# Plain fp32 products in place of three rounded ones, in a transformer block with windowed attention and experts

**Profiler page.** How to read it: one execution, slowest core, us unless ns; L and a number is a source line. 1 busy time by engine, 2 the same in 40 slices (tenths; PEclk the granted TensorE clock), 3 DMA queues, 4 the chain that set the end, 5 groups by cost and what they waited for, 6 DMA issues and landing times.

```text
span 528.1 us, 9827 instructions
## 1 busy us (share of the span) xinstructions
PE 463.4 (88%) x3295; PEld 385.8 (73%) x3297; DVE 385.5 (73%) x530; ACT 291.9 (55%) x768; POOL 320.2 (61%) x226
## 2 busy tenths in 40 slices
PE   2786589999999998998999998977699999999995
PEld 0674478877877887887887877856587777877874
DVE  2999987897897897897897897755555434454443
ACT  3663376656756656756656656475474444444441
POOL 2345676796796796796796797710134455445531
PEclk9979679999999999999999999999779999999999
DMA  8910330150150150150150120160021322332311
GB/s 256 313 57 1 74 110 2 27 161 0 27 158 0 26 158 0 25 159 0 23 160 0 23 53 2 27 187 2 26 71 48 123 81 97 104 87 88 104 50 40
DMA packets 17320, 38.95 MB, mean 74 GB/s; under 512 B 2384, under 2 KB 8656, under 8 KB 16784
## 3 DMA queue, kind: packets, MB, share of 16 engines
q1 hardware_dynamic: 17040, 38.26, 25.0%
q10 hardware_dynamic: 256, 0.39, 0.3%
HBM read 29.73 MB, written 1.05 MB: 58 GB/s over the span
## 4 chain that ended last, share of the span: by engine, by line
PE 46%; DVE 23%; POOL 14%; issue 10%; ACT 3%; DMA 2%; DVEq 1%; POOLq 0%; SPq 0%; ACTq 0%
PE bank L1108 29%; PE bank L1339 8%; POOL rot_b L419 5%; POOL rot_b L416 5%; DVE k_t L819 4%; DVE rot_a L812 3%; DVE q_t L819 3%; POOL w_lo L272 3%; DVE probs L949 2%; PE bank L1324 2%; POOL wo_lo L406 2%; PE bank L1239 2%; DMA lora_raw<-in_lora_pairs 2%; DVE w_raw L796 2%; PE bank L1248 1%
## 5 line engine op out<-in xcount | busy, mean ns | idle before, releaser
L1108 PE MATMUL bank<-hi_t,w_hi 128*128 128x512 f32 x240 | 102.1, 426 | 15.4 <-POOL w_lo L272 5.5
L416 POOL TENSOR_TENSOR rot_b<-qk_raw,sin_sb 64x512 f32<-64x512 f32 x60 | 90.0, 1499 | 29.9 <-DVE k_t L819 16.4
L1108 PE MATMUL bank<-lo_t,w_hi 128*128 128x512 f32 x240 | 97.5, 406 | 0.0
L1108 PE MATMUL bank<-hi_t,w_lo 128*128 128x512 f32 x240 | 97.1, 405 | 0.0
L419 POOL TENSOR_TENSOR rot_b<-qk_raw,sin_sb 64x512 f32<-64x512 f32 x60 | 93.0, 1550 | 4.7
L473 POOL TENSOR_TENSOR w_lo<-w_raw,w_hi 128x640 fp32r<-128x640 f32 x28 | 44.0, 1573 | 79.9 <-ACT w_hi L631 79.7
L655 ACT ACTIVATE probs<-probs,neg_max 128x128 f32<-128x128 f32 x128 | 49.7, 393 | 54.6 <-DVE neg_max L952 54.6
L812 DVE TENSOR_TENSOR rot_a<-qk_raw,cos_sb 128x512 f32<-128x512 f32 x64 | 78.0, 1228 | 1.4
L1108 PEld LDWEIGHTS bank<-hi_t,w_hi 128*128 128x128 f32 x240 | 47.4, 197 | 29.9 <-issue 15.1
L563 ACT ACTIVATE qk_raw<-bank 128x512 f32<-128x512 f32 x64 | 38.1, 595 | 31.8 <-PE bank L1108 23.2
L1108 PEld LDWEIGHTS bank<-hi_t,w_lo 128*128 128x128 f32 x240 | 47.1, 196 | 10.9
(11 more groups left out here) (152 smaller groups left out, 1229.7 us busy)
## 6 DMA issues: line engine op xcount, KB each, us to landing
w_raw<-in_w_up SPq DMA_DIRECT2D x28, 320.0 KB, 2.9
w_raw<-in_w_qkv SPq DMA_DIRECT2D x8, 768.0 KB, 6.9
v_off<-v_sb SPq DMA_DIRECT2D x8, 512.0 KB, 6.0
v_off<-v_sb SPq DMA_DIRECT2D x8, 448.0 KB, 4.0
wo_raw<-in_w_down SPq DMA_DIRECT2D x28, 128.0 KB, 2.0
lora_raw<-in_lora_pairs SPq DMA_DIRECT2D x9, 384.0 KB, 5.4
wo_raw<-in_w_o SPq DMA_DIRECT2D x8, 256.0 KB, 6.2
x_sb<-in_x SPq DMA_DIRECT2D x1, 1024.0 KB, 7.6
```

The lines of the kernel that those rows point to most:

```text
L416: pool.tensor_tensor(out=rot_b[0:64, i % 2], in0=qk_raw[64:128, i % 4], in1=sin_sb[64:128, cols], op=ALU.mult).then_inc(rot_b_half, 1)
L1108: last = pe.matmul(dst, lhs(a, at), rhs(b, at), start=n == 1, stop=n == 3 * len(contraction), **more)
```

**Timings so far.**

| what | value |
|---|---|
| time, median of 3 runs | 530.14 us (528.26 to 530.6) |
| span of the profiled execution | 528.1 us |
| mean granted clock of TensorE | 0.964 |
| TensorE busy | 463.4 us (88%) |
| VectorE busy | 385.5 us (73%) |
| GpSimd busy | 320.2 us (61%) |
| ScalarE busy | 291.9 us (55%) |
| TensorE's share of the chain that ended last | 46% |
| VectorE's and GpSimd's shares of that chain | 23% and 14% |

**Reference program.**

```python
mod = (_silu(L0_c) @ L0_wmod).reshape(L0_c.shape[0], 6, 1, -1)
...
h = _layernorm(x, axis=-1) * (1 + ca) + sa
x = x + ga * _L0_attn_ref(h, ...)
h = _layernorm(x, axis=-1) * (1 + cb) + sb
x = x + gb * _L0_ffn_ref(h, ...)
...
# attention
h = x * jax.lax.rsqrt(jnp.mean(x * x, axis=-1, keepdims=True) + EPS) * norm_w
Q = _lora_proj(h, wq, qA, qB, lora_scale)      # h @ Wb.T + h @ A.T @ Bm.T * scale
K = _lora_proj(h, wk, kA, kB, lora_scale)
V = _lora_proj(h, wv, vA, vB, lora_scale)
...
Q = _apply_rope(Q, cos, sin)
K = _apply_rope(K, cos, sin)
valid = (j <= i) & (j >= i - WIN + 1)
attn = jax.nn.softmax(scores + mask[None, None], axis=-1)
out = jnp.einsum('bhqk,bhkd->bhqd', attn, V)
out = _lora_proj(out, wo, oA, oB, lora_scale)
return residual + out
...
# experts
topk_w, topk_idx = jax.lax.top_k(jax.nn.softmax(x @ gate_w.T), K)
y_all = jnp.einsum('eti,eih->eth', jax.nn.silu(h) * g, w2)
y = jnp.sum(y_sel * topk_w[..., None], axis=1)
shared = jax.nn.silu(x @ sw1) * (x @ sw3) @ sw2
```

**Change tried.** Each group of three rounded products becomes one fp32 product that reads the loaded weights and the unrounded activations. The LoRA and gate products become fp32 as well, over all 128 partitions, with zeros below the rows in use. The roundings go (`split_lora_hi`, `split_lora_lo`, `hi_of_weights`, `lo_of_weights`, `hi_of_wo`, `lo_of_wo`, `lo_of_h`, `hi_of_z`, `lo_of_z`, `hi_of_up`, `lo_of_up`, `hi_of_down`, `lo_of_down`, `hi`, `lo`, and the kinds `GH`, `PH`, `GR`, `XL`, `GL`, `PL`, `GT`, `U`, `ZL` of the lists). The expert weights get buffers of their own, four chunks deep, that are loaded early; a pair's weights are loaded once the projections that read the buffer are done; the LoRA weights are loaded without copies and in two buffers.

```diff
-            def three(dst, lhs, rhs, contraction, **more):
-                n = 0
+            def whole(dst, lhs, rhs, contraction):
                 for at in contraction:
-                    for a, b in ((0, 0), (0, 1), (1, 0)):
-                        n += 1
-                        last = pe.matmul(dst, lhs(a, at), rhs(b, at), start=n == 1,
-                                         stop=n == 3 * len(contraction), **more)
+                    last = pe.matmul(dst, lhs(at), rhs(at), start=at == contraction[0],
+                                     stop=at == contraction[-1])
                 return last
...
-                three(of[0], lambda a, k: w_parts[a][:, slot, k, col:col + 128],
-                      lambda b, k: t_parts[b][:, k, half * 512:half * 512 + 512], range(KD)) \
+                whole(of[0], lambda k: w_raw[:, slot, k, col:col + 128],
+                       lambda k: h_t[:, k, half * 512:half * 512 + 512], range(KD)) \
                     .then_inc(filled, 1)
...
-                    last = pe.matmul(of[0][:, k * 256:k * 256 + 256],
-                                     lora_c[:, m * 256 + k * 128:m * 256 + k * 128 + 128],
-                                     lora_p[:, m * 256:m * 256 + 256], start=True, stop=True)
+                    last = whole(of[0][:, k * 256:k * 256 + 256],
+                                  lambda _: lora_c[:, at + k * 128:at + k * 128 + 128],
+                                  lambda _: lora_p[:, part, at:at + 256], range(1))
...
                 for m in range(2):
-                    last = three(bank[2 + 2 * slot + m][:, :],
...
+                    last = whole(bank[2 + 2 * (s % 2) + m][:, :],
+                                  lambda k: up_sb[:, s, m * 256 + k * 128:m * 256 + k * 128 + 128],
+                                  lambda k: h2_t[:, k, cols], range(KD))
...
-                return pe.matmul(bank[6 + slot][:, :], w_hi[0:GK, slot, 0, 512:UPW],
-                                 gate_t[:, half], start=True, stop=True)
+                cols = slice(half * 512, half * 512 + 512)
+                whole(bank[6 + s % 2][:, :], lambda _: up_sb[:, s, 512:UPW],
+                       lambda _: gate_t[:, cols], range(1)).then_inc(gated, 1)
...
                 for b in range(4):
-                    dst = bank[b // 2][:, (b % 2) * 256:(b % 2) * 256 + 256]
-                    for a, w in ((0, 0), (0, 1), (1, 0)):
-                        last = pe.matmul(dst, o_parts[a][:, slot, b * 128:b * 128 + 128],
-                                         wo_parts[w][:, slot, 0], start=False, stop=True,
-                                         skip_group_check=True)
+                    last = pe.matmul(bank[b // 2][:, (b % 2) * 256:(b % 2) * 256 + 256],
+                                     probs[:, s % 2, b * 128:b * 128 + 128], down_sb[:, s],
+                                     start=False, stop=True, skip_group_check=True)
                 last.then_inc(down_done, 1)
...
                 if "G" in kinds:
-                    sp.wait_ge(lora_lo, p + 3)
-                    load_lora(p + 3)
-                    sp.wait_ge(w_lo_done, p * 3 + 3)
+
+                    sp.wait_ge(filled, p * FILLS + FILLS_AHEAD)
                     load_pair(p + 2, slot)
-                    sp.wait_ge(wo_lo_done, p + 1)
-                    load_wo(p + 2, slot)
+                    load_lora(p + 3, 1 - slot)
                 if "V" in kinds:
 
                     _, kept, _, value, _ = fill(p, at["V", 3])
                     sp.wait_ge(kept, value)
                     move_values(1 - slot)
+                if "G" in kinds:
+                    sp.wait_ge(w_ready, p * 4 + 4)
+                    load_wo(p + 2, slot)
...
-                        act.activation(o_hi[:, n % 2], unit_bank("X", n, not at)[:, :], ACT.Copy) \
-                            .then_inc(oh_kept, 1)
+                        act.activation(o_t[:, n % 2], unit_bank("X", n, not at)[:, :], ACT.Copy) \
+                            .then_inc(ot_kept, 1)
...
+                if not isinstance(c, int) or c >= 2:
+                    dve.wait_ge(down_done, c - 1)
```

More of the change, by code:

```diff
@@ L19 @@
 SHARED = 3
-GK = 2 * E + 1
+GK = E + 1
 UPW = 5 * 128
@@ L69 @@
             ("X", 0), ("T", 2), ("X", 1), ("T", 3), ("O", 2), ("O", 3), ("X", 2), ("X", 3),
-            ("ZR", 0), ("U", 0), ("ZH", 0), ("ZH", 1), ("U", 1)]
+            ("ZR", 0), ("ZH", 0), ("ZH", 1)]
 DVE_LAST = [("M", 0), ("M", 1), ("QC", 6), ("QC", 7), ("N", 0), ("M", 2), ("N", 1), ("M", 3),
-            ("XL", 0), ("N", 2), ("XL", 1), ("N", 3), ("W", 0), ("W", 1), ("XL", 2), ("XL", 3),
-            ("ZV", 0), ("W", 2), ("W", 3), ("ZN", 0), ("ZL", 0), ("ZL", 1)]
+            ("N", 2), ("N", 3), ("W", 0), ("W", 1),
+            ("ZV", 0), ("W", 2), ("W", 3), ("ZN", 0)]
 FILL_KINDS = "QVGP"
@@ L87, in build @@
           gate_w, w_up, w_down, tie, out):
-    f32, f32r, bf16 = mybir.dt.float32, mybir.dt.float32r, mybir.dt.bfloat16
+    f32, bf16 = mybir.dt.float32, mybir.dt.bfloat16
     ALU, ACT, AX = mybir.AluOpType, mybir.ActivationFunctionType, mybir.AxisListType
@@ L101, in build @@
         res = sb("res", [128, NB, D])
-        hi_t = sb("hi_t", [128, KD, T], f32r)
-        lo_t = sb("lo_t", [128, KD, T], f32r)
+        h_t = sb("h_t", [128, KD, T])
         cos_sb = sb("cos_sb", [128, T])
@@ L108, in build @@
         w_raw = sb("w_raw", [128, 2, KD, PW])
[L109 to L115, removed]
+        lora_p = sb("lora_p", [128, 2, 4 * D])
+        lora_c = sb("lora_c", [128, 4 * D])
         wo_raw = sb("wo_raw", [128, 2, 2, D])
-        wo_hi = sb("wo_hi", [128, 2, 2, D], f32r)
-        wo_lo = sb("wo_lo", [128, 2, 2, D], f32r)
+        up_sb = sb("up_sb", [128, 4, UPW])
+        down_sb = sb("down_sb", [128, 4, D])
+        gate_t = sb("gate_t", [128, T])
         q_t = sb("q_t", [128, 2, 2, T])
@@ L128, in build @@
         o_norm = sb("o_norm", [128, 2, 512])
-        o_hi = sb("o_hi", [128, 2, 512], f32r)
-        o_lo = sb("o_lo", [128, 2, 512], f32r)
+        o_t = sb("o_t", [128, 2, 512])
         neg_max = sb("neg_max", [128, 2, 4])
@@ L195, in build @@
         ld_wo = [sem("ld_wo0"), sem("ld_wo1")]
+        padded = sem("padded")
         ld_up = [sem(f"ld_up{i}") for i in range(4)]
@@ L222, in build @@
         rot_a_done, rot_b_done, rotated = sem("rot_a_done"), sem("rot_b_done"), sem("rotated")
[L223 to L230, removed]
-            sem("logits"), sem("lg_done"), sem("lg_exp"), sem("gating"), sem("gates_done"),
[L232 to L238, removed]
+        wo_gated = sem("wo_gated")
+        res_done, z_done, z_turned, z_kept = (
+            sem("res_done"), sem("z_done"), sem("z_turned"), sem("z_kept"))
+        logits, lg_done, lg_exp, gating, gates_done, g_turned, gates_kept = (
+            sem("logits"), sem("lg_done"), sem("lg_exp"), sem("gating"), sem("gates_done"),
+            sem("g_turned"), sem("gates_kept"))
+        up_done, gated, silu_done, mul_done, act_done = (
+            sem("up_done"), sem("gated"), sem("silu_done"), sem("mul_done"), sem("act_done"))
         down_done, y_scaled, y_done, stored = (
@@ L311, in load_wo, with load_lora @@
                     .then_inc(ld_wo[slot], 16)
-            def load_lora(n):
-                sp.dma_start(lora_raw[:, :], lora_pairs[bass.ds(n, 1)].rearrange("o r n -> (o r) n")) \
+            def load_lora(n, slot):
+                sp.dma_start(lora_p[0:R, slot], lora_pairs[bass.ds(n, 1)].rearrange("o r n -> (o r) n")) \
                     .then_inc(ld_lora, 16)
@@ L320, in move_values, with load_up, load_down @@
                 sp.dma_start(v_off[64:128, slot, :], v_sb[0:64, slot, :]).then_inc(v_moved[slot], 16)
-            load_lora(0)
+            sp.wait_ge(padded, 2)
+            def load_up(c, s):
+                sp.dma_start(up_sb[:, s], w_up[bass.ds(c, 1)].rearrange("o p n -> (o p) n")) \
+                    .then_inc(ld_up[s], 16)
+            def load_down(c, s):
+                sp.dma_start(down_sb[:, s], w_down[bass.ds(c, 1)].rearrange("o p n -> (o p) n")) \
+                    .then_inc(ld_down[s], 16)
+            load_lora(0, 0)
             sp.dma_start(wm_sb[:, :, 3 * D:5 * D], w_mod[:, :, 3 * D:5 * D]).then_inc(ld_mod_b, 16)
@@ L332, in _ @@
                 sp.dma_start(dst, src).then_inc(ld_tab, 16)
-            sp.wait_ge(lora_lo, 1)
-            load_lora(1)
+            load_lora(1, 1)
             load_wo(0, 0)
@@ L338, in _ @@
             sp.dma_start(mask_sb[:, :, :], mask).then_inc(ld_mask, 16)
-            sp.wait_ge(lora_lo, 2)
-            load_lora(2)
+            for s in range(4):
+                load_up(s, s)
+                load_down(s, s)
+            sp.wait_ge(filled, 3)
+            load_lora(2, 0)
             _, kept, _, value, _ = ahead("V", 3)
@@ L400, in _ @@
         def _(pool):
+            pool.memset(lora_c[:, :], 0.0).then_inc(padded, 1)
+            pool.memset(lora_p[:, :, :], 0.0).then_inc(padded, 1)
```

(238 more changed lines are left out.)

162 lines of the change are left out of this document (10 added, 152 removed), and 15 rows, old and new, of tables (ACT_STEP, DVE_STEP).

**Forecast.** The prediction took TensorE to bound both the expert and attention stretches. It summed 530 + 32 (experts) + 15 (attention) - 7 (shorter start and way into experts) = 570 us, and predicted 568 us, 8 in 10 between 550 and 586.

**Outcome.** New time over old: 1.081, so slower.

The changed kernel takes 572.3 us (571.87 to 572.82, four runs) beside 529.9 us before: a ratio of 1.081, with a 95% interval of 1.079 to 1.083. The span of the profiled execution is 570.4 us at a mean granted clock of 0.987.

The account below looks back on a forecast made before the run.

Parts of the forecast that it names:

- The price of a plain product, 0.86 us for 512 columns and 0.43 for 256: Experts and attention: one plain fp32 product costs 0.86 or 0.43 us, against 0.69 or 0.41 for three rounded products.
- An expert chunk from 4.81 to 6.0 us: Experts: each chunk takes about 1.2 us more on TensorE, about 32 us over 28 chunks.
- An attention step about 2 us longer: Attention: 5.5 to 6.5 us more TensorE work, mostly closed idle time; net about 2 us a step, 15 over seven.
- the switches between the two kinds of product: Attention step: changes between plain fp32 and rounded products on TensorE vanish; no size given.
- A later load of the weights, behind which a fold may wait: Attention: the next pair's load starts only as a step begins, so its fold may wait; no separate size given.
- A shorter start and a shorter way into the experts, 5 to 8 us: Start of the kernel and the way into the experts: together they give back 5 to 8 us.
- The way to not slower: a step held by the rotations, which would fall to 38 us: Attention: GpSimd and VectorE rotations behind roundings held the step; -35 us over seven, total about 528; faster 0.04, same 0.03.
- the first two terms: Experts about 32 us more over 28 chunks, and attention 15 us more over seven steps.

**Why the prediction came true.**

The forecast was 568 us, with 550 to 586 as its range, and the time is 572.3. The kernel became slower for the cause that the forecast named: TensorE bounds both stretches, and one plain fp32 product costs it more than the three rounded products that it replaces (0.86 us against 0.69 for 512 columns). The run that shows it outright has the changed kernel read fixed rounded tiles in three fp32r products (one for the gate and LoRA), with the roundings still gone: it takes 484.9 us. The plain products therefore cost 572.3 - 484.9 = 87 us, and all else in the change (roundings gone, shorter start, the gate at full height) gives back 529.9 - 484.9 = 45 us of it. With a single fp32r product in place of each plain one the kernel takes 397.3 us, in one run, and TensorE's share of the chain falls to 16%.

Point by point:

- *The price of a plain product, 0.86 us for 512 columns and 0.43 for 256.* It is the price measured, but it was read wrongly twice, and the two mistakes cancelled by luck. The modulation's plain fp32 products, at the start of the kernel before, showed records 0.86 and 0.43 us apart at a granted clock of 1.00, and the forecast took a record for a product at full clock. A plain product leaves two records, and that stretch ran at half rate. The same eight records of 256 columns last 3.62 us in the kernel before and 1.89 us in the changed kernel, while the profile grants 1.00 in both. This step failed, though the sum didn't suffer.
- *An expert chunk from 4.81 to 6.0 us.* It went to 6.02, as four up products, a gate and four down products: 4 x 0.86 + 0.86 + 4 x 0.43. The forecast counted 28 whole chunks at 1.2 us more and wrote 32 us (it is 33.6). Only 25 chunks have a gate, and the first chunks are worked between the products of the router; the stretch of the experts gained 28.9 us, which is 24 chunks at 1.21.
- *An attention step about 2 us longer.* It is 3.9 us longer, 39.64 to 43.54, so this term was too small: 15 us for seven steps, and 21.6 measured, of which 20.0 lie in the second to the sixth step. The first gained nothing: before, it ran at a mean granted clock of 0.86 (0.97 after) and took 44.55 us, 44.06 after. TensorE's busy time in the step grew by 6.6 us (36.95 to 43.54), just over the forecast's 5.5 to 6.5, which counted sixteen products of values and output where a step has 32. Against that stood the 2.7 us of idle time, "about 3 us" in the forecast, and all of it closed. What the forecast took off beyond that, about 1 us, with the switches between the two kinds of product as its reason, is not found in the trace. The 43 us that it called a step was a window of its own choosing.
- *A later load of the weights, behind which a fold may wait.* It costs nothing here: TensorE doesn't wait once in five steps of the changed kernel.
- *A shorter start and a shorter way into the experts, 5 to 8 us.* They gave 6.9 and 1.3 us.
- *The way to not slower: a step held by the rotations, which would fall to 38 us.* Half of it is true. The step was held in part by the roundings beside the rotations, and with three fp32r products on fixed tiles and no roundings it falls to 37.0 us. But the plain products fill that gap and go past it.

The sum of the forecast (+32, +15, -7) and that of the trace (+28.9, +21.6, -8.2) come out within 3 us of each other because the first two terms err in opposite directions, which is luck too.

**What to carry to other kernels.**

Where TensorE has no idle time to spare, price a matmul by what one of its type takes in the trace and not by the number of instructions: here one plain fp32 product took 0.86 us for 512 columns where three fp32r products took 0.69, and a single fp32r product 0.23. The work that splitting puts on the other engines is worth only the waits that it causes on TensorE, 2.7 us of a step here (0.6 us were left where three fp32r products were kept without the roundings), so taking it away paid less than the products cost. What is a single fp32r product already (the gate, the LoRA products) should stay one: these made 31.5 of the 87 us that the plain products cost. With the gate and LoRA products alone put back to one fp32r product each, on fixed tiles, the kernel took 540.8 us and was still 2.0% slower than before (1.7% to 2.4%).

Before a record's time is used as the price of an operation, divide the number of records by the number of operations in the program, and compare the same operation at another place of the span.

**What the runs showed of the hardware.**

**A plain fp32 product with 128 columns of weights leaves two records, each at half the rate of an fp32r record.** The two together took 0.86 us for 512 columns, an fp32r product 0.23. The Trainium skill, in "Perfetto Trace Analysis", section Engine Utilization, halves TensorE's rate for FP32_LOW_HIGH. The trace agrees for each record, with 0.43 us for 512 columns, but the product has two of them, and so runs at about a quarter.

**The granted clock of the page stood at 1.00 while TensorE ran at half rate.** The modulation products of the kernel before (timeline of TensorE):

```profile
18.25 3.62 PE L1117 MATMUL bank<-v_off,v_sb 128*128 128x256 f32 x8
```

and the stretch around them, with 1.00 as the granted clock:

```profile
18.20:21.50 3.30, 3.30 (x11) 2.67 (x9) 3.27 (x5) 1.85 (x10) 0.00 (x0) 1.00 1.06 236
```

The same eight in the changed kernel:

```profile
16.15 1.89 PE L887 MATMUL bank<-v_off,v_sb 128*128 128x256 f32 x8
```

and the stretch around those:

```profile
16.10:18.50 2.40, 2.40 (x12) 1.94 (x12) 2.36 (x4) 1.86 (x9) 0.40 (x1) 1.00 1.02 195
```

Twice the time at the same granted clock is what the lower of the two levels (1.2 against 2.4 GHz) would give; that it was the clock is read from the times alone, as the granted clock doesn't show it. The DMA engines were as busy in both stretches (1.06 and 1.02). It went either way from run to run: the same eight records took 3.62 us again with three fp32r products on fixed tiles elsewhere, and 1.89 us with only the gate and LoRA products on fixed tiles. In both kernels TensorE had done nothing for the first 9 to 10 us. The Trainium skill warns of this in "TensorE: Matmul & The Clock Gate", section Seeing it yourself: the events of the clock gate in a trace have been seen to be unreliable. These rows bear it out.

**A short gate product of 17 rows cost 0.43 us, and one of 128 rows 0.23 us.** The first is a chunk of the kernel before, the second the chunk with three fp32r products on fixed tiles; the twelve down products behind it also fell from 1.63 to 1.43 us. For those the kernel before decides it: where no gate of 17 rows is ahead of them, the same twelve take 1.43 us there too. Not every change of height costs this: two LoRA products of 96 rows between products of 128 rows took 0.24 us from the start of the first to the start of what follows, 0.12 each. For the gate's own 0.43 us, height and fixed tiles were not tried apart.
